# Four value buffers and another order of VectorE's work in an attention and feed-forward layer

## The diff under test

Value buffers become four instead of two, so that a chunk waits for the store of the chunk four before it. The values are one running sequence of halves: where two slots (8 and 16) took a second chunk besides their own, four slots (5, 9, 13, 17) now take a third half at their end. VectorE's order within a slot changes: the four picks stand first; sum and inverse of the same chunk come after the transposes, then the statistics, and then the late evictions (in every fourth slot, one of them ahead of the statistics).

```diff
-TWICE = (-1, 8, 16)
+THRICE = (5, 9, 13, 17)
 VLAST = NCH - 5
-VSLOT = sorted(list(range(-1, VLAST + 1)) + list(TWICE))
 def slots():
+    values = iter([(c // 4, "v", c % 4, b) for c in range(NCH) for b in range(2)])
...
             first, then = HALVES[i % 4]
-            if len(chunks) == 2:
-                then = then + ["v", "v"]
+            if i in THRICE:
+                then = then + ["v"]
...
-        values = iter([(c // 4, "v", c % 4, b) for c in chunks for b in range(2)])
...
+        vtok2 = sb("vtok2", O0 + 32768, 1024, BF16)
+        vtok3 = sb("vtok3", O0 + 34816, 1024, BF16)
...
-                        if c >= 2 and b == 0:
-                            ve.wait_ge(d_vs[(c - 2) % 4], 128 * ((c - 2) // 4 + 1))
-                        ve.tensor_tensor(vtok[c % 2][:, b * 512:(b + 1) * 512], PR[n % 4][:, :],
+                        if c >= 4 and b == 0:
+                            ve.wait_ge(d_vs[c % 4], 128 * (c // 4))
+                        ve.tensor_tensor(vtok[c % 4][:, b * 512:(b + 1) * 512], PR[n % 4][:, :],
...
-                    if i >= 1:
-                        total(i - 1)
                     if i >= 0:
-                        pick_odd(i, 0)
-                    if i >= 1:
-                        inverse(i - 1)
-                    if i >= 0:
-                        for b in range(1, 4):
+                        for b in range(4):
                             pick_odd(i, b)
-                    for u in early[:1]:
-                        evict(*u)
-                    if i >= 0:
                         largest(i)
-                    for u in early[1:]:
+                    for u in early:
                         evict(*u)
...
-                    if i % 4 == 1:
-                        if i >= 3:
-                            spread(i - 3)
-                            scale_of(i - 3)
-                        for u in late:
-                            evict(*u)
-                    else:
-                        for u in late[:1]:
-                            evict(*u)
-                        if i >= 3:
-                            spread(i - 3)
-                        for u in late[1:2]:
-                            evict(*u)
-                        if i >= 3:
-                            scale_of(i - 3)
-                        for u in late[2:]:
-                            evict(*u)
+                    if i >= 0:
+                        total(i)
+                        inverse(i)
+
+                    for u in late[:int(i % 4 == 2)]:
+                        evict(*u)
+                    if i >= 3:
+                        spread(i - 3)
+                        scale_of(i - 3)
+                    for u in late[int(i % 4 == 2):]:
+                        evict(*u)
...
-                total(NCH - 1)
-                inverse(NCH - 1)
```

More of the change, by code:

```diff
@@ L56 @@
          [f"q{a}" for a in range(4, 8)])
-TWICE = (-1, 8, 16)
+THRICE = (5, 9, 13, 17)
 VLAST = NCH - 5
-VSLOT = sorted(list(range(-1, VLAST + 1)) + list(TWICE))
 def slots():
     plan, n = {}, 0
+    values = iter([(c // 4, "v", c % 4, b) for c in range(NCH) for b in range(2)])
     for i in range(-1, NCH):
-        chunks = [c for c in range(NCH) if VSLOT[c] == i]
         if i == -1:
@@ L203, in build_nc @@
         x1Tb = [x1Tb0, x1Tb1]
-        vtok = [vtok0, vtok1]
+        vtok = [vtok0, vtok1, vtok2, vtok3]
         lat = [lat0, lat1]
@@ L661, in hidden @@
                     if n == 4:
-                        ve.wait_ge(d_vs[3], 128 * (NCH // 4))
+                        ve.wait_ge(d_vs[1], 128 * (NCH // 4))
                     elif n == EARLY:
@@ L798, in values_out @@
                                 for t in range(2):
-                                    sp.dma_start(rows[b, t], vtok[c % 2][2 * b + t:128:8, :].rearrange(
+                                    sp.dma_start(rows[b, t], vtok[c % 4][2 * b + t:128:8, :].rearrange(
                                         "p (g d) -> p g d", d=64)).then_inc(d_vs[c % 4], 16)
@@ L992, in _ @@
                         gp.wait_ge(p_pr, NUSE)
-                        gp.wait_ge(d_vs[2], 128 * (NCH // 4))
+                        gp.wait_ge(d_vs[0], 128 * (NCH // 4))
                     if i >= NCH - 4:
```

## The computation

```python
# layer 0, post-norm; attention is among the 16 heads of one token
q = x @ Wq + bq
kv = (x @ Wdown + bdown) @ Wup + bup          # latent of 256 columns
k, v = jnp.split(kv.reshape(B, T, H, 2 * Dh), 2, axis=-1)
q, k = apply_rope(q), apply_rope(k)
att = softmax(einsum('bthd,btgd->bthg', q, k) / sqrt(Dh))
out = einsum('bthg,btgd->bthd', att, v).reshape(B, T, D) @ Wout + bout
x = layernorm(x + out)
h = silu(x @ wg.T) * (x @ wu.T)               # int8-like weights, scale 1/127
x = layernorm(x + h @ wdn.T)
```

## Baseline

| what | us |
|---|---|
| median of 3 runs | 1431.09 (1430.74 to 1432.74) |
| the profiled execution | 1431.74 |
| its span, slowest core | 1430.2 |
| TensorE busy in the span | 1362.2 (95%) |
| VectorE busy | 539.1 (38%) |
| ScalarE busy | 399.4 (28%) |
| GpSimd busy | 323.1 (23%) |
| TensorE busy from 56 to 73 us (17 us) | 7.64 |
| TensorE busy from 124 to 195 us (71 us) | 64.38 |
| TensorE busy from 195 to 265 us (70 us) | 65.24 |
| TensorE busy from 546 to 616 us (70 us) | 70.00 |

### Its profile

The page is one execution under the profiler, slowest core; times in us unless marked ns, Lnnn a source line. Parts: engine busy times, 40 slices in busy tenths (PEclk is TensorE's granted clock), DMA queues, the critical chain, the costliest instruction groups (busy, mean ns, idle before and its releaser), DMA issues.

```text
span 1430.2 us, 25347 instructions; the slowest of 8 cores (1426.5 to 1430.2 us)
## 1 busy us (share of the span) xinstructions
PE 1362.2 (95%) x8960; PEld 687.5 (48%) x8960; DVE 539.1 (38%) x946; ACT 399.4 (28%) x762; POOL 323.1 (23%) x514
## 2 busy tenths in 40 slices
PE   5689899899999999999999999999999999999997
PEld 4466556566644444444444444444444444444443
DVE  2178787777885122113122222221221221222222
ACT  2266556566663111111111111111111111111111
POOL 4056566576778100001000000100000000000000
PEclk9799999999999999999999999999999999999999
DMA  9958778798888912002001200200120030010001
GB/s 149 183 83 160 154 152 169 139 188 169 161 170 166 163 66 59 1 16 84 20 1 60 59 0 16 89 15 1 59 60 0 22 95 2 0 60 30 1 23 66
DMA packets 145896, 111.26 MB, mean 78 GB/s; under 512 B 109168, under 2 KB 109168, under 8 KB 145776
## 3 DMA queue, kind: packets, MB, share of 16 engines
q0 software_dynamic: 22752, 50.87, 20.6%
q1 hardware_dynamic: 123024, 58.78, 16.2%
HBM read 100.69 MB, written 33.55 MB: 94 GB/s over the span
## 4 chain that ended last, share of the span: by engine, by line
PE 86%; DVE 4%; SPq 3%; issue 3%; DMA 1%; ACT 1%; POOL 0%; DVEq 0%; ACTq 0%; POOLq 0%
PE S L426 23%; PE PR L382 22%; PE PR L395 22%; PE S L364 7%; PE PR L275 5%; SPq L799 3%; PE PR L287 2%; PE PR L266 1%; PE PR L295 1%; PE S L348 1%; DVE Sc L601 1%; ACT Sc L495 1%; DMA xT<-xt 1%; DVE st L647 1%; DMA v_s<-vtok 1%
## 5 line engine op out<-in xcount | busy, mean ns | idle before, releaser
L382 PE MATMUL PR<-x1Tb,wg 128*128 128x512 bf16 x1536 | 362.9, 379 | 0.8 <-DVE vtok L584 0.8
L395 PE MATMUL PR<-x1Tb,wu 128*128 128x512 bf16 x1536 | 362.9, 379 | 0.0
L426 PE MATMUL S<-wdn,h 128*128 128x512 bf16 x1536 | 332.8, 379 | 0.0
L674 DVE TENSOR_TENSOR h<-PR,sil 128x512 bf16<-128x512 f32 x192 | 132.7, 691 | 499.7 <-PE PR L395 499.6
L526 ACT ACTIVATE sil<-PR 128x512 bf16<-128x512 f32 x192 | 114.7, 597 | 571.7 <-PE PR L382 571.7
L382 PEld LDWEIGHTS PR<-x1Tb,wg 128*128 128x128 bf16 x1536 | 150.1, 98 | 181.8 <-issue 0.9
L426 PEld LDWEIGHTS S<-wdn,h 128*128 128x128 bf16 x1536 | 150.3, 98 | 181.2
L395 PEld LDWEIGHTS PR<-x1Tb,wu 128*128 128x128 bf16 x1536 | 150.1, 98 | 180.9
L1031 POOL TENSOR_TENSOR vep<-mv,bias_sb 128x1 f32<-128x1 f32 x32 | 6.1, 190 | 911.0 <-DVE mv L785 911.0
L773 DVE SCALAR_TENSOR_TENSOR r<-S,x1k 128x512 f32<-128x512 f32 x64 | 44.2, 691 | 231.5 <-PE S L426 231.5
L275 PE MATMUL PR<-xT,wq 128*64 128x256 bf16 x2048 | 122.9, 276 | 1.9 <-DMA wq<-wq 1.9
(11 more groups left out here) (59 smaller groups left out, 741.2 us busy)
## 6 DMA issues: line engine op xcount, KB each, us to landing
xk<-x POOLq DMA_DIRECT2D x32, 512.0 KB, 5.5
y<-r SPq DMA_DIRECT2D x32, 512.0 KB, 2.7
xT<-xt POOLq DMA_DIRECT2D x32, 256.0 KB, 8.4
v_s<-vtok SPq DMA_DIRECT2D x256, 32.0 KB, 3.6
V<-v_s SPq DMA_DIRECT2D x32, 256.0 KB, 5.0
x_s<-x SPq DMA_DIRECT2D x32, 256.0 KB, 5.7
x1k<-x_s SPq DMA_DIRECT2D x32, 256.0 KB, 2.6
wg<-wg POOLq DMA_DIRECT2D x24, 256.0 KB, 7.1
```

Of the source, the lines that this page charges most:

```text
L382: mm = pe.matmul(PR[2 * n % 4][:, :], wg[:, m * 1024 + j * 128:m * 1024 + (j + 1) * 128], x[:, j * 512:(j + 1) * 512], start=(j == 0), sto ...
L395: mm = pe.matmul(PR[(2 * n + 1) % 4][:, :], wu[:, m * 1024 + j * 128:m * 1024 + (j + 1) * 128], x[:, j * 512:(j + 1) * 512], start=(j == 0 ...
L426: mm = pe.matmul(DB[n % 4], h[:, o:o + 128], wdn[:, k * 1024 + hf * 512:k * 1024 + (hf + 1) * 512], start=(j == 0), stop=(j == MT - 1))
L674: ve.tensor_tensor(h[:, o:o + 512], PR[(2 * n + 1) % 4][:, :], sil[n % 2][:, :], ALU.mult).then_inc(v_h, 1)
```

## Timing with the edit

New time over old: 0.9972, so close to no change.

| | before | after |
|---|---|---|
| median of 20 runs each, us | 1431.39 | 1428.96 |
| ratio after / before, with 95% interval | | 0.9972 (0.996 to 0.9985) |
| profiled execution, us | 1431.74 | 1428.23 |
| span of the slowest core, us | 1430.2 | 1426.7 |
| mean span of the 8 cores, us | 1427.7 | 1421.8 |

The account below looks back on a forecast made before the run. TensorE was taken to bound the kernel, busy 95% of the span, with time to win only in the attention stage. Terms of 6.6, 7.5 and 3.5 us sum to 17.6, taken as 17: 1414 us, range 1407 to 1422.

Parts of the forecast that it names:

- the start: First product with the values, attention start: four buffers let it begin at 72.9 us instead of 79.5, held by value loads; 6.6 us.
- the reordered picks: Remaining attention slots: sum and inverse leave the path before the picks, saving 0.45 us in some eight slots; 3.5 us.
- Matmuls and DMA bytes are the same.: Whole kernel: the change leaves the matmuls and the bytes moved by DMA as they were; no time counted for it.
- the doubled chunks: Slots 8 and 16: spread halves and four buffers end VectorE's buffer waits, of which some 4 us per slot reach TensorE; 7.5 us.
- The strongest way to the other side: VectorE, awaiting exponentials before evicting, stalls each of 28 slots by 0.3 us net; value loads hold the start; 1440 us; slower: 0.03.

## Review

### Why the prediction was wrong

The direction held, the size did not: 1414 us was forecast, in a range from 1407 to 1422, and 1428.96 was measured, against 1431.39 before. Of the 17 us forecast 14.6 are missing. Roughly, a stall that the prediction did not have took 6.8, the start fell short by 4.8, and the reordered picks by about 2. (A slot is TensorE's work around one chunk of 128 tokens in the attention stage.) Even without the stall the kernel took 1422.1 us, at the edge of the range.

**The step that failed: "Matmuls and DMA bytes are the same."** From this the prediction took it that the new order of VectorE could only take time from the waits it shortens, or stall VectorE itself. The same bytes moved at other times. The sum and the inverse now come at the end of a slot and no longer among the picks of the next one, so GpSimd gets through its chain earlier and issues its weight and input loads earlier: from 2.3 us after the kernel's first DMA transpose to 0.4 us ahead of it. On the slowest core the DMA engines then nearly stop (9 GB/s from 216 to 218 us), and a fetch of TensorE's code takes 8.5 us instead of 0.9; TensorE stands still for 6.1 us in slot 14 of the attention stage and runs the 16 matmuls behind the gap in 6.39 us instead of 3.63. Five of the eight cores have such a gap of 2 to 6 us; on the other four of them the fetch takes 1.0 to 1.5 us, but its packet begins only 2.5 to 4.3 us into the slot, where the kernel before had it between 0.5 us ahead of the slot and 1.5 us into it. In each execution compared some core ended at 1424 us or later, though others ended at 1416 to 1420; the slowest core is the metric. This is the main cause of the outcome. With these loads held back by one wait, and nothing else changed, the kernel took 1422.1 us and no core had the gap; so the collision cost 6.8 us (1428.96 - 1422.12). With the old order put back in the new kernel it took 1423.9 us, with no gap over 0.4 us; with the new order alone in the old kernel it took 1443.6 us, with the gap. That the loads' time causes the loss is shown by these runs; that it does so through late code is read from the traces and was not tested by itself.

**Right: the doubled chunks.** The prediction counted 7.5 us from four buffers and from spreading the second chunks of slots 8 and 16 as third halves over four slots. Slots 8 to 11 and 16 to 19 became 7.9 us shorter, and slots 4 to 7 0.4 us longer by the half that moved there. With four buffers alone, the kernel took 1424 to 1426 us; they alone take 6.2 us from the same stretches. The third halves, set beside them under the old order, bring 0.7 us in sum (slots 4 to 13 0.3 us longer, slots 15 to 27 1.0 us shorter), a difference of two batches.

**The start, 6.6 us forecast, 1.8 us measured.** The forecast let the first product with the values start at 72.9 us, when the row of their load ended before, instead of at 79.54. The mechanism was right: the wait for the buffer ended, and TensorE came to wait for the values. The size was off in three places. The values came later than that: the load's row ended between 72.9 and 75.9 us on the eight cores (before, between 71.2 and 72.9; why it is later stays open), and the product began another 0.4 to 1.9 us behind the row, at 73.9 to 76.7 us. The 79.54 us of before was the slowest core's; the mean of the eight was 78.5, and after the change it is 75.2. That leaves 3.3 us. Then, as the standstill now lies right before the product, the matmuls behind it run in part at the lower of TensorE's two clocks (1.2 and 2.4 GHz; granted 0.77 of the higher over 7 us): about 1.5 us more in their first three groups ((1.07 - 0.64) + (1.03 - 0.60) + (2.62 - 1.94)). Before, such a standstill ended at 67.4 us; the granted clock was 0.54 from there to 72 us and 1.00 from 72 us on.

**The picks, 3.5 us forecast, at best 1.7 us measured.** The picks are VectorE's first work on a slot's scores; the forecast took the sum and the inverse of the softmax out of their way. In the eight slots from 20 to 27, which take no third halves, nothing was won: 95.1 us instead of 94.7, though the wait before the product with the values fell from 1.27 to 0.93 us in two of them. The forecast put the sum and the inverse into idle time of VectorE. In the slots with three late evictions there is none: VectorE is busy almost without a break from the transposes to the next picks, and work moved ahead of the evictions makes them, and the picks behind them, later; new waits of 0.3 and 0.65 us stand behind them, in slots 23 and 27 of the slowest core. With the loads held back the new kernel was 1.7 us faster than with the old order put back (1422.1 against 1423.9, measured in different batches); that is about what the order is worth by itself; from slot 4 on the slots of the two show 1.1 us of it.

**The strongest way to the other side** was told as VectorE waiting in its own slot for the exponentials. That wait appears only at the start, on every core (8.8 to 12.3 us, 10.6 on the slowest, while TensorE waits for the values anyway), and it cost nothing that the slots behind it show. The order did cost time, but through GpSimd's loads and TensorE's code.

### What to carry to other kernels

An order of work on one engine is also a schedule of every DMA that is issued behind it. Before moving work on an engine off the critical path, list which transfers it releases, when they will now start, and what else stands on the DMA engines then; here a shift of 2.6 us decided about 6.8 us. When cores that do the same work begin to spread, look for a gap of TensorE with nothing to wait for ("issue"), and set the start and the packet time of the instruction fetches beside it. And read the arrival of data from the engine that waits for them, not from the end of the row that issues the transfer (here 0.4 to 1.9 us earlier).

### What the runs showed of the hardware

- TensorE's code appears to come over the same DMA engines as the data: its fetches, q8 by inference, were late where the data stalled. A fetch of 16 KB took 0.9 to 2.5 us in the traces before and after, and 8.5 us once, and TensorE then went dry 4 us after its packet had begun (216.6 against 212.5 us).
- GpSimd's loads and a DMA transpose that start within 0.4 us of each other can bring the DMA engines to a near stop: eight value stores took 12.54, 16.31 and 11.76 us to be issued in three kernels, and 7.06 and 7.67 us where the loads came 2.3 to 3.5 us later. It doesn't happen each time: over the first eight transposes of each core in all eight traces the stores behind a transpose took more than 9 us in 20 of 81 cases with a weight load within 0.4 us of it, in 5 of 171 with one 0.4 to 2 us away, and in none of 260 with the nearest further off. What decides among the 81, and how the two block each other inside the DMA engines, stays open; no run here shows it.
